# The second combined matrix made with 64x64 quarter tiles, four at a time

### What is the reference?

```python
def reference(x, ctx, Wq, Wkv, Wout, Wffn):
    qp = layernorm(x) @ Wq.T                      # 16 heads of 64
    k, v = split(ctx @ Wkv.T, 2)
    attn = softmax(where(causal, qh @ kh.T / 8, min))   # per head, 64 keys
    x = x + merge_heads(attn @ vh) @ Wout.T
    # then an FFN: values rounded to e4m3 by one scale each, one matmul, bf16
    return x + scaled_mm(quant(layernorm(x)), quant(Wffn).T)
```

### What does the change do?

Quarter tiles in place of zero blocks.

Before, the stationary operand of a chunk of N is a 128x128 block-diagonal tile, the values of two heads with zero blocks beside them, so half of each array pass multiplies zeros. Now the values lie without zeros (`v_rows`), and each matmul uses a quarter: 64 rows of contraction, 64 output partitions, 512 columns. Two chunks (four heads) are made at once, four quarters one after another in the program for each pass and half, into both PSUM buffers. The four pairs are put ahead of the M product, after its chunks 2 and 5, and behind it. So that the keys' columns of M match, the heads of each four take the order 0, 2, 1, 3. ScalarE and VectorE take the chunks of N in twos, in another order among their other work of step 0. The zeroing of the values' tile goes, and they come in 2 transfers instead of 4.

```diff
-        v_diag = sb("v_diag", [P, 2, NP, P], F16)
+        v_rows = sb("v_rows", [P, 2, NP, SK], F16)
...
+        def place(h):
+            return h // 4 * 4 + (0, 2, 1, 3)[h % 4]
+
+        PAIRS_AT = (0, 3, 6, 8)
...
-            def make_n(j, n):
-                to = grow_ps[j % 2]
-                pe.wait_ge(grow_free[j % 2], n)
+            def make_n_pair(b, m):
+                for k in range(2):
+                    pe.wait_ge(grow_free[k], uses(b, 1, 2 * m + k))
                 for i, (vs, ws) in enumerate(PASSES):
                     for half in range(2):
                         cols = slice(half * HALF, (half + 1) * HALF)
-                        mm = nc.tensor.matmul(to[:, cols], v_diag[:, vs, j, :], wo_t[:, ws, j, cols],
-                                              start=(i == 0), stop=(i == len(PASSES) - 1))
-                mm.then_inc(grow_full[j % 2], 1)
+                        for q, j in enumerate((2 * m, 2 * m + 1)):
+                            keys = (EVEN, ODD)[q]
+                            for k, rows in enumerate((EVEN, ODD)):
+                                mm = nc.tensor.matmul(grow_ps[k][keys, cols], v_rows[rows, vs, j, :],
+                                                      wo_t[rows, ws, j, cols],
+                                                      start=(i == 0), stop=(i == len(PASSES) - 1))
+                                if i == len(PASSES) - 1 and half == 1 and q == 1:
+                                    mm.then_inc(grow_full[k], 1)
...
                     def between(c):
-                        if n_here and c < CT:
-                            make_n(c, uses(b, 1, c))
+                        if n_here and c in PAIRS_AT:
+                            make_n_pair(b, PAIRS_AT.index(c))
...
@@ VectorE, step
                 if here:
                     grow_n(0)
+                    grow_n(1)
                 if not (known and t == 0):
                     statistics(t - 1, 1 - e)
-                if here:
-                    grow_n(1)
                 if ahead:
                     variance(t + 2, e)
                 if here:
                     grow_n(2)
+                    grow_n(3)
                 if not (known and t == 0):
                     peak(t - 1, 1 - e)
                 if ahead:
                     normalise(t + 2, e)
                 if here:
-                    grow_n(3)
+                    grow_n(4)
+                    grow_n(5)
                 if ahead:
                     x_low(t + 2, e)
                 if here:
-                    for c in range(4, CT):
-                        grow_n(c)
+                    grow_n(6)
+                    grow_n(7)
```

More of the change, by code:

```diff
@@ L181, in xattn_ffn_kernel @@
         const_made = sem("const_made")
-        diag_zeroed = sem("diag_zeroed")
         got_ctx = sem("got_ctx")
@@ L359, in load_v @@
                 for s in range(2):
-                    for rows in (EVEN, ODD):
-                        sp.dma_start(v_diag[rows, s, :, rows], of(s, rows)).then_inc(got_v, 16)
+                    sp.dma_start(v_rows[:, s], of(s)).then_inc(got_v, 16)
             def move_wq(i):
@@ L396, in _ @@
             load_x(xa, got_xa, 3, 1)
-            sp.wait_ge(diag_zeroed, 1)
             sp.wait_ge(v_split, 1)
-            load_v(lambda s, rows: (v_hi_t, v_lo_t)[s][rows, :, 0:SK])
+            load_v(lambda s: (v_hi_t, v_lo_t)[s][:, :, 0:SK])
             for s, src in enumerate((v_hi_t, v_lo_t)):
@@ L415, in next_v @@
                 sp.wait_ge(grow_full[1], uses(b - 1, 1, CT - 1) + 1)
-                load_v(lambda s, rows: kv_dram[s, rows, NP:NG, bass.ds(b * SK, SK)])
+                load_v(lambda s: kv_dram[s, :, NP:NG, bass.ds(b * SK, SK)])
             def step(b, tt, e, t):
@@ L491, in _ @@
             nc.gpsimd.tensor_copy(ident_bf[:], ident[:]).then_inc(const_made, 1)
-            nc.gpsimd.memset(flat(v_diag), 0.0).then_inc(diag_zeroed, 1)
             for i in range(2):
@@ L575, in make_m @@
                 for h in range(NH):
-                    cols = to[:, h * SK:(h + 1) * SK]
+                    cols = to[:, place(h) * SK:(place(h) + 1) * SK]
                     w = wq_stack[:, h, ct * P:(ct + 1) * P]
@@ L624, in step @@
                 if n_here:
-                    pe.wait_ge(got_v, 64 * b + 64)
+                    pe.wait_ge(got_v, 32 * b + 32)
                 if not known or t + 1 < T:
@@ L846, in step @@
                         act.wait_ge(kv_stored, 64)
-                    for c in range(2):
+                    for c in range(4):
                         grow_n(c)
@@ L851, in step @@
                 if is_step(tt, 0):
-                    for c in range(2, 4):
-                        grow_n(c)
+                    grow_n(4)
                 piece = QUANT_AT.get((b, tt))
@@ L859, in step @@
                 if is_step(tt, 0):
-                    for c in range(4, CT):
+                    for c in range(5, CT):
                         grow_n(c)
```

### What did one profiled run look like?

One profiled execution on the slowest core, in us unless ns is written; L12 is line 12 of the kernel. 1 busy time (PEld: TensorE's weight loads), 2 busy tenths in 40 slices (PEclk: granted clock), 3 DMA queues, 4 the chain that ended last, 5 costly groups with the idle time before them and its releaser, 6 DMA issues.

```text
span 1844.3 us, 25927 instructions
## 1 busy us (share of the span) xinstructions
PE 1783.0 (97%) x10314; PEld 859.8 (47%) x10346; DVE 1343.0 (73%) x1839; ACT 695.6 (38%) x644; POOL 188.9 (10%) x144
## 2 busy tenths in 40 slices
PE   7689999999999999999999999999999999799998
PEld 4434454445444544454445444544454444355554
DVE  6766678667866777777777777777777664677775
ACT  6632233223321332233223322332233222688886
POOL 1000000000000000000000000000000011255555
PEclk9899999999999999999999999999999999899999
DMA  9564545553455445544554454445443544677763
GB/s 315 153 174 117 142 92 114 126 141 94 107 133 134 101 106 134 120 115 105 135 120 115 104 136 120 115 105 136 120 115 90 139 103 126 239 270 266 273 239 136
DMA packets 371798, 263.91 MB, mean 143 GB/s; under 512 B 322560, under 2 KB 325120, under 8 KB 371200
## 3 DMA queue, kind: packets, MB, share of 16 engines
q1 hardware_dynamic: 371712, 262.71, 53.2%
HBM read 119.28 MB, written 71.30 MB: 103 GB/s over the span
## 4 chain that ended last, share of the span: by engine, by line
issue 89%; POOL 9%; PE 1%; DVE 0%; POOLq 0%; DMA 0%; ACT 0%; DVEq 0%
POOL m_buf L517 4%; POOL tile_space L517 3%; POOL rstd_x L500 1%; PE ps_all L557 1%; POOL rstd L510 1%; DVE amax L986 0%; DMA tile_space<-in_ctx_dram 0%; PE ps_all L547 0%; POOLq L504 0%; POOL amax_all L495 0%; DVE tile_space L980 0%; PE ps_all L537 0%; POOLq L516 0%; ACT wo_t L755 0%; POOLq L499 0%
## 5 line engine op out<-in xcount | busy, mean ns | idle before, releaser
L600 PE MATMUL ps_all<-m_buf,tile_space 128*128 128x512 f16 x3072 | 686.3, 380 | 4.7 <-DVE wo_t L1193 4.7
L600 PE MATMUL ps_all<-n_buf,tile_space 128*128 128x512 f16 x3024 | 671.0, 379 | 0.0
L600 PEld LDWEIGHTS ps_all<-m_buf,tile_space 128*128 128x128 f16 x3072 | 301.0, 98 | 368.4 <-issue 5.1
L600 PEld LDWEIGHTS ps_all<-n_buf,tile_space 128*128 128x128 f16 x3024 | 292.3, 98 | 343.6
L725 PE MATMUL ps_all<-wo_t,tile_space 128*128 128x512 bf16 x992 | 231.5, 381 | 2.8 <-DVE tile_space L1296 1.2
L821 ACT ACTIVATE tile_space<-tile_space,neg_mean 128x1024 f32<-128x1024 f32 x63 | 72.4, 1150 | 305.1 <-DVE neg_mean L1094 305.1
L817 ACT ACTIVATE tile_space<-tile_space,score_scale 128x1024 f32<-128x1024 f32 x64 | 73.5, 1148 | 289.5 <-DVE tile_space L1064 289.5
L500 POOL TENSOR_TENSOR rstd_x<-veps_x,minus_half 128x1 f32<-128x1 f32 x64 | 35.3, 552 | 1427.9 <-DVE veps_x L1037 1427.9
L725 PEld LDWEIGHTS ps_all<-wo_t,tile_space 128*128 128x128 bf16 x1024 | 98.0, 98 | 107.9 <-issue 2.1
L1068 DVE TENSOR_REDUCE hsum<-tile_space 128x16 f32<-128x1024 f32 x64 | 78.1, 1220 | 77.8 <-ACT tile_space L817 77.8
L813 ACT ACTIVATE tile_space<-tile_space 128x1024 f16<-128x1024 f32 x64 | 67.6, 1057 | 175.5 <-DVE tile_space L1074 175.5
(11 more groups left out here) (126 smaller groups left out, 1735.1 us busy)
## 6 DMA issues: line engine op xcount, KB each, us to landing
tile_space<-in_x_dram SPq DMA_DIRECT2D x128, 512.0 KB, 3.9
x_scratch<-tile_space SPq DMA_DIRECT2D x64, 512.0 KB, 3.0
m_buf<-x_scratch SPq DMA_DIRECT2D x32, 512.0 KB, 4.3
tile_space<-x_scratch SPq DMA_DIRECT2D x32, 512.0 KB, 4.1
out_dram<-m_buf SPq DMA_DIRECT2D x32, 512.0 KB, 2.9
out_dram<-tile_space SPq DMA_DIRECT2D x32, 512.0 KB, 2.9
m_buf<-in_L_xattn_Wq_dram SPq DMA_DIRECT2D x4, 1024.0 KB, 11.1
n_buf<-in_L_xattn_Wout_dram SPq DMA_DIRECT2D x2, 2048.0 KB, 18.3
```

Source lines behind the costliest of these rows:

```text
L600: mm = nc.tensor.matmul(to[:, cols], left[:, ls, c * P:(c + 1) * P], right[:, rs, c, cols], start=(c == 0 and i == 0), stop=(c == CT - 1 a ...
```

### How long did it take before?

| | |
|---|---|
| time, median of 3 runs | 1843.22 us (1842.73 to 1843.46) |
| the profiled execution: time, span | 1846.13 us, 1844.3 us |
| TensorE busy | 1783.0 us (97%) |
| VectorE busy | 1343.0 us (73%) |
| ScalarE busy | 695.6 us (38%) |
| matmuls of N's growth (L589) | 384, 94.8 us busy, 7.5 us idle ahead of them |
| granted TensorE clock, mean | 0.987 |

### What was expected?

TensorE was taken as the bound: 41 us possible over 8 batches, cut by PSUM-buffer waits to 19 us and by mode changes to 12 us. The forecast was 1828 us, range 1812 to 1851, with 0.73 chance of faster.

### What happened to the run time?

The kernel now needs 1.1% less time.

The kernel takes 1823.27 us after the change (1822.61 to 1824.41, 4 runs), against 1842.97 us for the kernel before in the same runs: ratio 0.9891, 95% interval 0.9878 to 0.9904, 19.7 us less. The forecast was 1828 us, between 1812 and 1851.

What follows compares the result with a forecast made beforehand.

Steps and rivals of the forecast that it cites:

- That TensorE sets the pace there, and that four quarters overlap: First chunk of N to product with N: TensorE has no gap; four quarters at once make a pair 1.30 us, not 2.59.
- That about half of the possible gain would be lost to waits for the PSUM buffers: Between pairs: of 5.2 us a batch, only 2.4 us saved, as third pair waits about 0.7 us, fourth about 2.
- That the fourth pair waits behind VectorE: Ahead of the fourth pair in step 0: about 2 us of wait for PSUM buffers, behind VectorE's work.
- The price of a change between whole array and quarters: Emptying TensorE's pipeline at each change: 0.16 us, twice a pair, partly hidden in waits, leaving about 1.5 us saved a batch.
- The two sums: Savings on TensorE's path over 8 batches: 19 us without the price of changing mode, 12 us with it.
- The lower saving: With the price of mode changes: about 1.5 us a batch, 12 us in all; holds if a change drains the engine.
- The higher one: Without that price: product with N starts some 18.4 us after the first pair, against 20.72; 2.4 us a batch, 19 us.
- The ways to end slower (two quarters at a time, or one): Quarters not overlapping four deep: two at a time about 1851 us, one about 1926 us; chance of slower 0.21.

### Why was the prediction right, and which of its terms were off?

The kernel became 19.7 us faster, 1842.97 to 1823.27 us, within the forecast range and close to its 1828 us. The main cause is that four quarter matmuls run at once. Two chunks of N, 12 whole-array matmuls at 0.216 us, had taken 2.59 us of an engine with no gap; 24 quarter matmuls take 1.42 us. With the new places and orders but whole-array matmuls the kernel took 1855.88 us, 13 us more than before: nothing of the gain comes from placement, and the quarters give 32.6 us there.

The sum of one step 0, by the trace of the fourth batch:

| from the first matmul of N to the product with N | us |
|---|---|
| before | 20.72 |
| eight blocks of 1.295 us become four | -5.18 |
| entering and leaving quarters, four times some 0.22 us | +0.88 |
| wait ahead of the fourth pair | +1.63 |
| after | 18.05 |

The last five batches go this way, 2.67 us less in each. The second and third save 2.4 us each, as they have waits ahead of the second and third pair too, and the first saves 5.5 us (26.72 to 21.19). That makes 23.7 us, near the 22.8 between the two profiled spans. The medians are 19.7 us apart, as the profiled execution before was 3.2 us above its median.

- **That TensorE sets the pace there, and that four quarters overlap: right.** The Trainium skill's TensorEngine Tiling (Array Packing), Tiling Modes, says that tiles run independently and different ones can load weights and multiply in parallel. The trace agrees: eight quarter records are open at a time, where a single stream, a record of 0.376 us started every 0.216 us, has at most two.
- **That about half of the possible gain would be lost to waits for the PSUM buffers: right in kind, not in size or place.** A pair of chunks in one block's time instead of two would save 41 us over the batches. The prediction took off 0.7 us a batch ahead of the third pair and 2 us ahead of the fourth. The third had no wait in six of the eight batches and 0.16 us in two, the fourth 1.63 us in all. It did not foresee the waits of 0.93 to 1.42 us ahead of the second pair in the first three batches.
- **That the fourth pair waits behind VectorE: wrong in its cause.** The buffers do come back from VectorE, but its peak and normalisation were done by then: it waited 0.98 and 0.63 us for ScalarE, which copied the next x between two chunks of N. With ScalarE taking chunk 5 ahead of that copy the wait fell to 0.91 us and the kernel took 1815.76 us. What is left is the time of the pair's own copies by ScalarE and VectorE, longer than the two M chunks ahead of the fourth pair; this is read from that run's trace, and no run put a third M chunk there.
- **The price of a change between whole array and quarters: mis-sized.** The estimate was 0.16 us each way, 0.32 a pair, partly hidden in waits, which left 0.9 us a batch (2.4 us saved without it, 1.5 with it). A pair takes 1.42 us where six matmul times are 1.295, and the three M blocks before the next pair take 3.98 us (649.17 to 653.15) where the kernel with whole-array pairs has 3.89 (663.39 to 667.28): 0.12 and 0.09, some 0.22 us a pair. Little of it is hidden, since most pairs have no wait, so a batch pays 0.88 us, about what the prediction had left. The Trainium skill's TensorEngine Tiling (Array Packing), Tiling Modes, says that a change of mode drains the engine. The trace has a price of this kind, these 0.22 us.
- **The two sums: near for the wrong reasons.** The lower saving, 12 us with the price, was too little because its waits were too long, 2.7 us a batch against 1.63 in the trace. The higher one, 19 us without a price, put the product with N 18.4 us after the first pair, and the trace has 18.05. That is partly luck: its waits were 1.07 us too long, and it left out the 0.88 us of price.
- **The ways to end slower (two quarters at a time, or one): did not come, but the order in the program decides it.** With a quarter's six matmuls side by side a pair took 2.80 us and the kernel 1858.10 us, slower than before the change.

The rest of the 41 us isn't all to be had by taking the wait away. With the last pair moved into the product with N that wait was gone and step 0 shrank by 1.70 us, but the kernel took 1820.52 us: VectorE then came to chunks 6 and 7 later, the softmax behind them ended later, and the next step's product with N waited 9.6 us in all for the turned probabilities. That VectorE's order carries this delay is read from the trace of that run; no run moved the softmax ahead of the chunks.

### What carries over to other kernels?

If a stationary matrix is half zeros in 64x64 blocks and TensorE is the bound, write the blocks as quarter matmuls and let neighbours in the program use different quarters: here 24 of them took 1.42 us where 12 whole-array matmuls took 2.59, and 2.80 us with a quarter's six side by side. Then look at once at who empties PSUM, since buffers are asked back sooner: another copy that stands between two of those copies can now cost time, here 0.72 us a batch (a wait of 1.63 us that fell to 0.91). A wait that is moved away from one product may stand again ahead of the next, so follow the softmax chain to its end before counting on it.

### What did the runs show of the hardware?

- The matmuls of a quarter can start while matmuls of another quarter, ahead of them in the program, still run, and even ahead of some that haven't started. With six of one quarter in a row, a quarter began 0.46 us after the one before it, as that one's third matmul started (660.36, 660.82, 661.28 and 661.75). A pair took 2.80 us, about half of 24 x 0.216 = 5.18 us, where neighbours on different quarters took 1.42. What sets the 0.46 us was not measured.
- By its record, the load of a 64x64 quarter's weights is no shorter than that of the whole array's (102 to 107 ns against a median of 98 ns for 128x128). The loads of a pair overlap, 24 within 1.01 us, and the pair still takes 1.42 us. At a change of mode the first load starts with its matmul (647.74 and 647.75), while in whole-array mode it starts 0.21 us ahead (660.59 and 660.80).
